# Where a routed decoder layer stores its zero rows and late routing weights, and how it loads the first expert

### What does this kernel compute?

```python
x = _layernorm(x + _L0_attn_ref(x, Wq, Wk, Wv, Wu, Wo))
x = _layernorm(x + _L0_xattn_ref(x, ctx_2048, mask, mask, Wq, bq, Wk, bk, Wv, bv))
x = _layernorm(x + _L0_ffn_ref(x, router_w, router_b, gate_up_w, gate_up_b, down_w, down_b))

def _L0_ffn_ref(...):
    logits = x @ router_weight.T + router_bias
    top_val, top_idx = jax.lax.top_k(logits, 4)
    top_val = jax.nn.softmax(top_val, axis=-1)
    router_scores = jnp.zeros_like(logits).at[jnp.arange(T)[:, None], top_idx].set(top_val)
    gate_up = jnp.einsum('th,ehd->etd', x, gate_up_proj) + gate_up_proj_bias[:, None, :]
    gate = jnp.minimum(gate_up[..., ::2], LIMIT)
    up = jnp.clip(gate_up[..., 1::2], -LIMIT, LIMIT)
    glu = gate * jax.nn.sigmoid(gate * ALPHA)
    out = jnp.einsum('etd,edh->eth', (up + 1.0) * glu, down_proj) + down_proj_bias[:, None, :]
    return (out * router_scores.T[:, :, None]).sum(axis=0)
```

### Which lines change?

The stores of zeros leave the route stage: GpSimd clears a part of the buffer of the early weights at the start, and the sync engine stores the zeros from it in the attention stage, once the first attention's last tile is gated. The first expert's weights are loaded by three DMAs, one for each matrix, in place of twelve. The late weights are stored between the loads of gate and up, and not behind all the other transfers; the loads of up and down are issued behind the wait for these weights. The other experts are still loaded by twelve DMAs each, so ScalarE's wait counts 16 for the first expert's matrix and 64 for each one after it.

```diff
--- before.py
+++ after.py
@@ -446,6 +446,9 @@
             sp.wait_ge(o_gated, NT)
             for b in range(1, 4):
                 load_mask(b)
+            sp.wait_ge(half_set, 3)
+            sp.wait_ge(R["loaded"], 80)
+            store_zeros(sp, S, R)
 
             for b in range(B - 1):
                 if b >= 1:
@@ -566,6 +569,7 @@
 
             nc.gpsimd.memset(minus_half[:], -0.5).then_inc(half_set, 1)
             nc.gpsimd.memset(minus_half2[:], -0.5).then_inc(half_set, 1)
+            nc.gpsimd.memset(R["weights"][:, 0:P + 2 * KC], 0.0).then_inc(half_set, 1)
             pool.wait_ge(half_set, 2)
             pool.wait_ge(half_set, 1)
 
@@ -641,7 +645,7 @@
             gate(NT - 1, 3)
             pool.wait_ge(proj_made, 3 * NT)
             nc.gpsimd.memset(v_aug, 1.0).then_inc(half_set, 1)
-            pool.wait_ge(half_set, 3)
+            pool.wait_ge(half_set, 4)
             fill_v(0, 0)
             token_rstd(NT - 2)
             fill_v(0, 1)
@@ -1161,7 +1165,7 @@
                     invert(b - 1)
                 if b == B - 2 and s == 7:
                     dve.wait_ge(b_made, USE["qk", B - 1, 3, 1] + 1)
-                    dve.wait_ge(R["loaded"], 80)
+                    dve.wait_ge(R["loaded"], 112)
                     dve.wait_ge(b_kept, USE["logits", 1] + 1)
                     top_experts(nc, dve, R, K, Z, 0)
                 if b == B - 2 and s == 9:
@@ -1646,6 +1650,15 @@
     }
 
 
+def store_zeros(sp, S, R):
+
+
+    for name, width in (("x2", D + 2 * E_), ("acc", D)):
+        sp.dma_start(S[name][TOK:TOK + P, :].rearrange("p (c d) -> p c d", c=KC),
+                     R["weights"][:, 0:width // KC].unsqueeze(1).to_broadcast([P, KC, width // KC])).then_inc(
+                         R["loaded"], 16)
+
+
 def load_router(sp, A, R):
     for dst, src in (("w", A["router_w"]), ("b", A["router_b"].to_broadcast([P, E_])), ("before", A["before"]),
                      ("iota_p", A["iota_p"]), ("iota_f", A["iota_f"])):
@@ -1878,12 +1891,12 @@
         R["weights_made"], 1)
 
 
-def store_weights(sp, S, R, K, part):
+def store_weights(engine, S, R, K, part):
 
     first, tiles = (0, EARLY_TILES) if part == 0 else GROUPS_OF[LATE]
-    sp.wait_ge(R["weights_made"], part + 1)
+    engine.wait_ge(R["weights_made"], part + 1)
     rows = S["x2"][first * P:(first + tiles) * P, D:D + 2 * E_]
-    sp.dma_start(rows.rearrange("(t p) e -> p t e", p=P), shaped(K["weights"], tiles, 2 * E_)).then_inc(
+    engine.dma_start(rows.rearrange("(t p) e -> p t e", p=P), shaped(K["weights"], tiles, 2 * E_)).then_inc(
         R["weights_stored"], 16)
 
 
@@ -1930,37 +1943,29 @@
         unset = sb("unset", [P, PLACES])
         expert_s = sb("expert_s", [1, TILES])
         new_f = sb("new_f", [1, TILES])
-        zero = sb("zero3", [P, P + 8])
 
         ps_r = ctx.enter_context(nc.psum_tensor("ps_r", [P, D], F32))
         ps_n = ctx.enter_context(nc.psum_tensor("ps_n", [P, D], F32))
 
-        set_ = sem("set3")
         rank_made = sem("rank_made")
-        dummy_stored = sem("dummy_stored")
 
         block = ctx.enter_context(nc.Block())
 
         @block.sync
         def _(sp):
-            load_weights(sp, A, W, 0)
+            for k in range(3):
+                sp.dma_start(W["raw"][:, k], A["w_expert"][0][:, k]).then_inc(W["loaded"][k], 16)
+                if k == 0:
+                    store_weights(sp, S, R, K, 1)
             load_biases(sp, A, W, 0, 0)
             load_biases(sp, A, W, 1, 1)
             sp.dma_start(W["ident"][:], A["ident"]).then_inc(W["small_loaded"][1], 16)
-            sp.wait_ge(set_, 1)
-            sp.dma_start(S["x2"][TOK:TOK + P, :].rearrange("p (c d) -> p c d", c=KC),
-                         zero[:].unsqueeze(1).to_broadcast([P, KC, P + 8])).then_inc(dummy_stored, 16)
-            sp.dma_start(S["acc"][TOK:TOK + P, :].rearrange("p (c d) -> p c d", c=KC),
-                         zero[:, 0:P].unsqueeze(1).to_broadcast([P, KC, P])).then_inc(dummy_stored, 16)
-            store_weights(sp, S, R, K, 1)
-            sp.wait_ge(dummy_stored, 32)
             sp.wait_ge(R["x2_stored"], 16 * (B + 1))
             sp.wait_ge(R["acc_stored"], 16 * (B + 1))
             sp.wait_ge(R["weights_stored"], 32)
 
         @block.gpsimd
         def _(pool):
-            nc.gpsimd.memset(zero[:], 0.0).then_inc(set_, 1)
             pool.wait_ge(R["slots_made"], LATE + 1)
             split_lo(nc, pool, W, 0, 0, 0, range(KC))
 
@@ -2057,8 +2062,7 @@
 
     for k in range(3):
         for c in range(KC):
-            if e > 0:
-                sp.wait_ge(W["lo"], 3 * KC * (e - 1) + KC * k + c + 1)
+            sp.wait_ge(W["lo"], 3 * KC * (e - 1) + KC * k + c + 1)
             sp.dma_start(W["raw"][:, k, c], A["w_expert"][e][:, k, c]).then_inc(W["loaded"][k], 16)
 
 
@@ -2069,7 +2073,7 @@
 def split_hi(nc, act, W, e, slot, k):
 
     dst = W["split"][:, bass.ds(slot, 1), k, 0].squeeze(1)
-    act.wait_ge(W["loaded"][k], 16 * KC * e + 16 * KC)
+    act.wait_ge(W["loaded"][k], 16 * KC * e + 16)
     nc.scalar.activation(dst, W["raw"][:, k], ACT.Copy).then_inc(W["hi"], 1)
```

### Where does the old version spend its time?

How to read it: one execution, slowest core, us unless ns; L and a number is a source line. 1 busy time by engine, 2 the same in 40 slices (tenths; PEclk the granted TensorE clock), 3 DMA queues, 4 the chain that set the end, 5 groups by cost and what they waited for, 6 DMA issues and landing times. The chain is left out here.

```text
span 1549.2 us, 27140 instructions
## 1 busy us (share of the span) xinstructions
PE 1439.1 (93%) x7546; PEld 1024.9 (66%) x7546; DVE 953.0 (62%) x1426; ACT 730.3 (47%) x1416; POOL 867.5 (56%) x706
## 2 busy tenths in 40 slices
PE   6999999789999999999949999999999999999990
PEld 5878888534444444443537888888888888888870
DVE  2334333777888878888945555555555555656554
ACT  4212221278777787776333444434344443444233
POOL 4435332554677658645646636656666666476222
PEclk9999999989999999999759999999999999999995
DMA  5201003455575585661175546656666566473326
GB/s 202 84 22 51 14 26 59 80 93 70 92 145 110 95 151 110 95 112 48 55 254 141 147 94 170 168 119 167 160 160 162 153 164 166 115 199 81 64 58 231
DMA packets 94926, 181.37 MB, mean 117 GB/s; under 512 B 19240, under 2 KB 22056, under 8 KB 94152
## 3 DMA queue, kind: packets, MB, share of 16 engines
q1 hardware_dynamic: 75096, 133.04, 34.2%
q0 software_dynamic: 18544, 46.13, 15.1%
q10 hardware_dynamic: 1152, 0.52, 0.2%
HBM read 116.32 MB, written 33.73 MB: 97 GB/s over the span
## 5 line engine op out<-in xcount | busy, mean ns | idle before, releaser
L948 DVE TENSOR_REDUCE stage<-ps_a 128x2 f32<-128x1024 f32 x256 | 300.2, 1217 | 71.5 <-PE ps_a L1297 70.5
L746 ACT ACTIVATE probs<-ps_b 128x512 f32<-128x512 f32 x504 | 274.3, 596 | 49.8 <-PE ps_b L1312 46.7
L2082 POOL TENSOR_TENSOR we_split<-we_raw,we_split 128x512 f32 (+1 forms) x192 | 248.7, 1535 | 80.7 <-ACT we_split L2073 78.8
L2404 PE MATMUL ps_y<-we_split,hT 128*128 x912 | 231.5, 402 | 2.7 <-DVE hT L2326 2.7
L2404 PE MATMUL ps_u<-we_split,xT 128*128 x912 | 230.9, 402 | 0.0
L2404 PE MATMUL ps_g<-we_split,xT 128*128 x912 | 226.9, 397 | 0.5 <-POOL we_split L2082 0.5
L2404 PEld LDWEIGHTS ps_g<-we_split,xT 128*128 128x128 f32 x912 | 171.9, 189 | 42.8 <-issue 0.9
L2404 PEld LDWEIGHTS ps_y<-we_split,hT 128*128 128x128 f32 x912 | 165.5, 188 | 37.9 <-issue 3.1
L2404 PEld LDWEIGHTS ps_u<-we_split,xT 128*128 128x128 f32 x912 | 166.2, 189 | 34.1
L2246 ACT ACTIVATE hT<-ps_h 128x512 fp32r<-128x512 f32 x76 | 45.3, 596 | 303.7 <-PE ps_h L2376 268.9
L2194 POOL DMA_INDIRECT scratch_acc<-x_keep,to_rows x76 | 121.2, 1595 | 112.5 <-issue 52.2
(11 more groups left out here) (345 smaller groups left out, 2210.8 us busy)
## 6 DMA issues: line engine op xcount, KB each, us to landing
we_raw<-in_w_expert SPq DMA_DIRECT2D x192, 256.0 KB
stack<-xT_raw SPq DMA_DIRECT2D x192, 128.0 KB, 5.6
we_bias<-in_b_expert SPq DMA_DIRECT2D x16, 768.0 KB, 4.5
stage<-in_w SPq DMA_DIRECT2D x5, 1024.0 KB, 5.4
xT_raw<-in_xT SPq DMA_DIRECT2D x4, 1024.0 KB, 6.9
x_tok<-in_x POOLq DMA_DIRECT2D x16, 256.0 KB, 3.0
acc_sb<-scratch_acc SPq DMA_DIRECT2D x8, 512.0 KB, 7.8
out<-res_sb SPq DMA_DIRECT2D x8, 512.0 KB, 4.6
```

The source lines that it names most:

```text
L746: nc.scalar.activation(probs[:, n % 3, h], src[:], ACT.Exp, scale=DH ** -0.5).then_inc(b_kept, 1)
L948: nc.vector.tensor_reduce(out[:, :, i, k % NC], ps_a[i][:], AX.X, ALU.max, negate=True).then_inc(a_kept[i], 1)
L2082: nc.gpsimd.tensor_tensor(lo, W["raw"][:, k, c], hi, ALU.subtract).then_inc(W["lo"], 1)
L2404: mm = nc.tensor.matmul(out[:], left[:, a, c], w[:, bass.ds(par, 1), k, b, c].squeeze(1), start=(n == 0), stop=(n == len(passes) - 1))
```

### How fast was the old version?

| | before |
|---|---|
| time, median of 3 (lowest to highest) | 1552.27 us (1546.77 to 1552.8) |
| profiled execution: its own time, its span | 1550.83 us, 1549.2 us |
| busy share: TensorE, VectorE, ScalarE, GpSimd | 93%, 62%, 47%, 56% |
| 775 to 795 us: TensorE busy, VectorE, ScalarE, GpSimd | 4.72, 11.98, 5.96, 5.29 us |
| 775 to 795 us: granted TensorE clock, DMA share, GB/s | 0.50, 0.85, 280 |
| 850 to 900 us (experts): TensorE busy, granted clock | 50.00 us, 1.00 |

### Did it help?

New time over old: 0.9971, so close to no change.

The changed kernel takes 1547.36 us (median of 20 runs, 1542.83 to 1552.39) beside 1550.72 us of the kernel before (median of 20, 1546.77 to 1555.88). The ratio is 0.9971 with a 95% interval of 0.9962 to 0.998: faster by about 4.5 us (0.0029 x 1550.72), between 3.1 and 5.9 us. The two medians lie 3.36 us apart, inside that interval.

What follows compares the result with a forecast made beforehand. The prediction took the sync engine's wait for the late store to end the route stage: at most 4.3 us to win, less about 0.5 for held loads, some 3.8 us; 1552.3 less 3.8 is 1548.5 us, range 1544 to 1553.

Steps and rivals of the forecast that it cites:

- What bounds the stage: Route stage: the sync engine's last wait ends it, 4.9 us for the late store, which lands 9.2 us after issue.
- Who ends it afterwards: Route stage after the change: the late store lands well before 790 us, so ScalarE's last copy ends the stage.
- The ceiling of the gain: Route stage: at most 4.3 us to win, from ScalarE's last copy (790.23) to the experts' first instruction (794.57).
- The hold of up and down: Weight loads in the route stage: up and down wait until 779.72 us, mostly covered by gate's transfer; about 0.5 us lost.
- The sum: Whole kernel: some 3.8 us won in the route stage, all on the path; 1552.3 less 3.8 is 1548.5 us.
- Zeros in the attention: Attention stage: the zeros cost two issues beside an engine that mostly waits there; counted as nothing.
- The way to slower: Route stage: up and down delayed by the full 4.2 us, experts' first products waiting some 4 us more; 1556 us.

### Why was the prediction right in its mechanism, and where its sum was off?

The main cause: before the change the route stage ended with the landing of a 32 KB store of the late weights that stood at the tail of the sync engine's queue, behind the weight loads, the biases and 528 KB of zeros. The stage was 18.98 us long from its first weight load, 4.34 us longer than ScalarE's last copy needed; afterwards it was 14.33 us. With the zeros alone put back at the tail it was 19.82 us and the kernel as slow as before (ratio 1.0005, 0.9992 to 1.0017). For the stage waited for the zeros too, and in the kernel before their second store landed only 0.2 us ahead of the late one (784.21 + 9.7 = 793.9, beside 794.1). Two lines of the kernel before, this store's issue and VectorE's last table:

```profile
784.21 0.64 SPq L1953 DMA_DIRECT2D scratch_acc<-zero  x1
...
788.54 0.42 DVE L2013 SCALAR_TENSOR_TENSOR place_token<-table,unset 128x256 uint32<-128x256 f32 x1
```

- **What bounds the stage (right).** The prediction said that a wait for a store ends the stage, and no compute engine. Before, the sync engine waited 4.9 us for the late store, which landed 9.2 us after its issue. Ahead of the loads of up and down it landed after 2.1 us, and the wait for it to land was gone. The Trainium skill, page "DMA: Bandwidth & Descriptors", section "Queues, rings and completion order", says that each DMA engine consumes descriptors in ring order and that a completion's semaphore write lands only after that engine's earlier writes. By that, a small store's landing follows what is queued ahead of it; the 2.1 us behind one load and the 9.2 us behind everything else agree.
- **Who ends it afterwards (right).** The prediction named ScalarE's last copy: it ended at 790.80, VectorE's last table at 790.12, and the experts began at 791.06.
- **The ceiling of the gain (mis-sized).** The prediction took 4.3 us as the most that could be won, as if the weights would arrive no sooner than before, with the last copy at 14.64 us after the first load. They came sooner: with the late store moved behind all three loads, so that no load waits for the late weights, the last copy ended at 13.04 us and the stage was 13.88 us long. VectorE's last table ended it there, 13.38 us after the first load's issue (13.37 us in the kernel before), and the prediction did not reckon with this end. The ceiling was 5.1 us (18.98 - 13.88). Either of two parts brings the last copy forward by itself: three large loads in the kernel before brought it to 13.20 us, and the zeros gone from this queue, with the late store behind twelve loads as small as before, to 13.50 us.
- **The hold of up and down (mis-sized; its effect on the stage came out by luck).** The prediction took off 0.5 us, as the delay of the last copy by holding these loads until the late weights are ready, most of it covered by gate's transfer. The hold delayed the last copy by 1.03 us (13.04 to 14.07). The stage grew by 0.45 us only (13.88 to 14.33), because without the hold the last copy was not its last end. And the price is this small only with three loads: with twelve, the hold moved the last copy from 13.50 to 16.18 us. I had not seen that the larger loads are what makes the hold cheap.
- **The sum (too small by 0.85 us).** In the stage the change won 5.10 us less 0.45 us, or 4.65 us, where 3.8 us were forecast: the weights that came 1.60 us sooner, which the sum left out, outweighed the hold that it took too small. The measured ratio of 0.9971 (0.9962 to 0.998) is 4.5 us, with an interval that includes both. That the time of 1547.36 us lay only 1.1 us under the forecast 1548.5 us says little: the sum started from 1552.3 us, the median of three runs, and the median of twenty is 1550.72 us.
- **Zeros in the attention (counted as nothing: nothing to be seen).** In the five traces with these stores in the attention the route began at 775.42 to 777.18 us, mean 776.5; in the three without them at 775.59 to 778.67 us, mean 776.8. The difference is inside the drift, in which a cost of some tenths of a us would not be seen.
- **The way to slower (did not happen).** The prediction feared that holding up and down would delay the last copy by the full wait for the late weights, which it put at 4.2 us (779.72 less 775.59 is 4.13). The delay was 1.03 us.

The stage has three ends, the last store that it waits for, ScalarE's last copy and VectorE's last table, and the latest of them ends it. One step at a time, the runs divide the 4.65 us among the parts in this order:

| the kernel before, and then one step more | stage, us | step, us |
|---|---|---|
| nothing changed | 18.98 | |
| three large loads | 18.28 | -0.70 |
| zeros moved into the attention | 15.50 | -2.78 |
| late store moved up, right behind the three loads | 13.88 | -1.62 |
| late store moved up again, between gate and up, with the hold (the changed kernel) | 14.33 | +0.45 |

In another order the same parts weigh otherwise, since a part wins nothing while a later end stands. With three loads and the zeros still at the tail, the late store ahead of up and down won nothing (19.82 us), and the moves of zeros and late store won 5.1 us with the twelve loads unchanged and not held (ratio 0.9973, 0.996 to 0.9986), as much as with three. So the large loads were not needed for the gain, and the last step lost a part of it.

### What carries over to other kernels?

Look at what the last wait of a stage is for: where it is a small store at the tail of a queue of bulk loads, its landing time is that of the queue, and moving it, or moving bulk that has no need to be there, wins up to the next end in line, and no more. So look for that next end first: here the zeros landed 0.2 us ahead of the small store, so moving the store by itself could win no more than that (an estimate from their landing times). When a queue must wait for data in its middle, issue what comes behind the wait in a few large transfers, or put the wait behind the loads. Judge such a change by the length of its stage, from one of its own events to the next stage's first instruction: here that told steps of half a microsecond apart, where the runs of one kernel spread over 9 us.

### What did the runs show of the hardware?

Large loads moved more at about the same busy share of the DMA engines. From 2 to 6 us after the first load's issue (columns: stretch, its length, busy us of TensorE, its weight loads, VectorE, ScalarE and GpSimd, granted TensorE clock, DMA share, GB/s), first twelve loads of 256 KB, in the kernel before and in the changed kernel with twelve loads that are not held:

```profile
777.60:781.60 4.00, 1.59 (x14) 1.32 (x14) 3.22 (x20) 0.23 (x1) 0.00 (x0) 0.50 0.97 301
```

```profile
778.10:782.10 4.00, 1.59 (x14) 1.31 (x14) 3.21 (x19) 0.23 (x1) 0.00 (x0) 0.50 1.00 318
```

then three loads of 1 MB that are not held, in the changed kernel with the late store behind all three and in the kernel before with its twelve loads made three:

```profile
777.40:781.40 4.00, 1.60 (x14) 1.32 (x14) 3.22 (x20) 0.78 (x2) 0.00 (x0) 0.50 0.94 379
```

```profile
780.70:784.70 4.00, 1.59 (x14) 1.32 (x14) 3.22 (x20) 0.71 (x2) 0.00 (x0) 0.50 0.93 369
```

That is 301 and 318 GB/s beside 379 and 369 GB/s, at shares of 0.97 and 1.00 beside 0.94 and 0.93. The Trainium skill, page "DMA: Bandwidth & Descriptors", section "Measured (HBM→SBUF, 128 partitions, SWDGE, issued from GpSimd)", has the rule "Batch DMAs to ≥1 MiB for ≥75% of peak"; these loads, issued by the sync engine, agree with its direction: twelve smaller loads in a row moved 14 to 21% less than three large ones.

Also unexpected: an issue can take long. That of the late store at the tail, behind the zeros, held the sync engine for 4.23 us before the change and for 6.03 us in the kernel before with three large loads, though the weights that it stores were ready in both. In the six other kernels the same issue took 0.37 to 0.43 us. What limits it was not tried.
